# Product keys: quarter-wise weighting, f16 joins, and shares held as 32-bit words of two f16 parts

**Profile.** One profiled execution on the slowest core, in us unless ns is written; L12 is line 12 of the kernel. 1 busy time (PEld: TensorE's weight loads), 2 busy tenths in 40 slices (PEclk: granted clock), 3 DMA queues, 4 the chain that ended last, 5 costly groups with the idle time before them and its releaser, 6 DMA issues. The chain is left out here.

```text
span 1311.0 us, 22294 instructions
## 1 busy us (share of the span) xinstructions
PE 1044.9 (80%) x7129; PEld 666.4 (51%) x7129; DVE 1022.6 (78%) x3588; ACT 789.4 (60%) x1176; POOL 485.0 (37%) x462
## 2 busy tenths in 40 slices
PE   6579995698888799745698898877787659998986
PEld 2246772133333577311477777742222237777776
DVE  4648996766633999595999999628999689999981
ACT  4356776034456577534577777656655556777773
POOL 1337895100003699333032222216656502232221
PEclk9788997579999999976588998888988967988988
DMA  8000002522200000000000000000000000000001
GB/s 202 3 0 1 1 1 43 127 50 38 40 2 0 0 1 0 0 0 0 1 2 1 2 2 2 1 0 1 0 1 0 0 1 2 2 2 1 2 2 33
DMA packets 29354, 18.72 MB, mean 14 GB/s; under 512 B 2859, under 2 KB 28220, under 8 KB 29244
## 3 DMA queue, kind: packets, MB, share of 16 engines
q1 hardware_dynamic: 26072, 14.74, 5.4%
q10 hardware_dynamic: 3172, 2.62, 0.7%
HBM read 12.96 MB, written 4.19 MB: 13 GB/s over the span
## 5 line engine op out<-in xcount | busy, mean ns | idle before, releaser
L601 POOL TENSOR_TENSOR hl<-h,hcut 128x512 fp32r<-128x512 f32 x128 | 183.4, 1466 | 46.3 <-DVE hcut L131 46.3
L1792 PE MATMUL psum<-paired,onehot 128*64 128x64 f16 x2048 | 149.9, 325 | 23.4 <-issue 12.6
L1792 PEld LDWEIGHTS psum<-paired,onehot 128*64 128x64 f16 x2048 | 144.7, 241 | 41.0 <-issue 40.7
L1911 ACT ACTIVATE paired<-rows 64x2048 f16<-64x2048 f16 x64 | 122.2, 1909 | 38.3 <-DVE rows L2153 37.1
L993 ACT ACTIVATE P<-psum 128x1024 f32<-128x1024 f32 x64 | 65.5, 1024 | 100.7 <-PE psum L1040 100.7
L2021 POOL TENSOR_TENSOR WG<-WG,G 128x1024 f32<-128x1024 f32 x32 | 77.3, 2414 | 130.3 <-DVE share L2138 90.0
L131 DVE TENSOR_SCALAR hcut<-h 128x512 uint32<-128x512 uint32 x128 | 110.0, 899 | 0.0
L681 ACT ACTIVATE h<-psum,smallT 128x512 f32<-128x512 f32 x128 | 85.2, 688 | 38.3 <-PE psum L139 38.2
L1438 POOL TENSOR_TENSOR Bu<-Bs,dtu 128x512 f32<-128x512 f32 x64 | 82.0, 1287 | 59.1 <-ACT Bs L1542 49.5
L1802 PE MATMUL psum<-high_part_of,ident 128*128 128x256 f32 x256 | 91.7, 504 | 12.6 <-ACT high_part_of L1919 12.4
L1145 DVE TENSOR_REDUCE m<-psum 128x2 f32<-128x512 f32 x128 | 81.1, 683 | 24.1 <-PE psum L1019 21.7
(11 more groups left out here) (301 smaller groups left out, 2452.6 us busy)
## 6 DMA issues: line engine op xcount, KB each, us to landing
slots<-attention_parts SPq DMA_DIRECT2D x32, 96.0 KB
attention_parts<-parts ACTq DMA_DIRECT2D x18, 128.0 KB, 4.0
slots<-attention_parts SPq DMA_DIRECT2D x32, 64.0 KB
xin<-in_L_attn_a_x_dram SPq DMA_DIRECT2D x4, 256.0 KB, 4.4
w<-in_L_ffn_w_dram SPq DMA_DIRECT2D x1, 1024.0 KB, 5.8
key_out<-in_L_ffn_key_out_dram SPq DMA_DIRECT2D x2, 512.0 KB
slots<-attention_parts SPq DMA_DIRECT2D x32, 32.0 KB
out_dram<-xout SPq DMA_DIRECT2D x4, 256.0 KB, 2.8
```

The costliest lines, as they stand in the source:

```text
L601: e.tensor_tensor(hl[:, x % 4, s, :], h[:, x % 4, s, :], hcut[:, x % 4, s, :], ALU.subtract).then_inc(low_ready, 1)
L1792: mm = e.matmul(k.psum[h * LOW:(h + 1) * LOW, O0 + 2 * q + i // 8, i % 8 * 4 * HI:(i % 8 + 1) * 4 * HI], onehot[:, a, :, n], paired[:, :, ...
L1911: e.activation(paired[half, r, :, :, a * OW:(a + 1) * OW], rows[half, :, :, a * OW:(a + 1) * OW], ACT.Copy).then_inc(pairs_ready, 1)
```

**Timings so far.**

- median of 3 executions: 1321.07 us (1320.72 to 1325.89)
- the profiled execution's own time / its span: 1312.85 us / 1311.0 us
- mean granted clock of PE: 0.875
- PE busy: 1044.9 us (80%)
- DVE busy: 1022.6 us (78%)
- ACT busy: 789.4 us (60%)
- POOL busy: 485.0 us (37%)

**Reference program.**

```python
def _L1_ffn_ref(inputs, gamma, beta, w_q, keys, key_in, key_out):   # h=8 heads, nk=32, ne=1024 experts, k=8
    xn = (x - mu) * jax.lax.rsqrt(var + BN_EPS) * gamma + beta
    q = (xn @ w_q.T).reshape(b, n, 2, h, kd).transpose(2, 0, 1, 3, 4)
    sim = jnp.einsum('pbnhd,hkpd->pbnhk', q, keys)
    s, i = jax.lax.top_k(sim, k)
    sx, sy = (s[0], s[1])
    ix, iy = (i[0], i[1])
    all_scores = (sx[..., :, None] + sy[..., None, :]).reshape(b, n, h, k * k)
    all_idx = (ix[..., :, None] * nk + iy[..., None, :]).reshape(b, n, h, k * k)
    scores, pk = jax.lax.top_k(all_scores, k)
    idx = jnp.take_along_axis(all_idx, pk, axis=-1)
    w_down = key_in[idx]
    w_up = key_out[idx]
    o = jnp.einsum('bnd,bnhkd->bnhk', inputs, w_down)
    o = jax.nn.gelu(o, approximate=False) * jax.nn.softmax(scores, axis=-1)
    return jnp.einsum('bnhk,bnhkd->bnd', o, w_up)
```

**Patch.** A share becomes one 32-bit word of two f16 parts, scaled up by 2^15: `rows` is made in one f32 multiply of half as many elements, and `paired` is copied word by word. The part that is read out and joined is now the low one, in f16, against an f16 identity. POOL weighs by quarters, two of them before `keys`. ACT's calls are reordered (both `weights_out` of the first half before `numbers`; `split_out` before the gelus; `low_out_of(p, 1, 1)` before `exponentials`), the subtraction `shift` comes earlier on DVE, and `top_keys` is cut at 12 and 20 of 32 searches, not at 16 and 16.

```diff
+LOWER, HIGHER = 0, 1
+UP = 2.0 ** 15
-        rows = sb("rows", [128, 2, HI, 128], F16)
-        paired = sb("paired", [128, 2, 2, HI, 128], F16)
+        rows = sb("rows", [128, HI, 128])
+        paired = sb("paired", [128, 2, HI, 2 * 128], F16)
-        high_part_of = sb("high_part_of", [128, 2, 2, 16, HI])
+        low_part_of = sb("low_part_of", [128, 2, 2, 16, HI], F16)
+        ident16 = sb("ident16", [128, 128], F16)
...
+        def part_of_share(s):
+
+            return shareT[:, :].rearrange("p (n s) -> p s n", s=2)[:, s]
...
-                                              onehot[:, a, :, n], paired[:, :, :, :, a * OW + n].rearrange("p r s j -> p (r s j)"),
+                                              onehot[:, a, :, n], paired[:, :, :, :].rearrange("p r j (n s) -> p n r j s", s=2)[:, a * OW + n],
...
-                            mm = e.matmul(k.psum[:, O0 + 2 * q + b, :].rearrange("p (m s j) -> p s m j", s=2, j=HI)[:, 1], k.ident[:, :],
-                                          high_part_of[:, q, b, :, :], start=False, stop=True, skip_group_check=True)
+                            mm = e.matmul(k.psum[:, O0 + 2 * q + b, :].rearrange("p (m j s) -> p s m j", s=2, j=HI)[:, HIGHER], ident16[:, :],
+                                          low_part_of[:, q, b, :, :], start=False, stop=True, skip_group_check=True)
...
-                    wait(e, wg_ready, 2 * p + 2)
+                    wait(e, wg_ready, QUARTERS * (p + 1))
...
-                    e.activation(shareT[:, 0, :], k.bank[TB][:, 256:384], ACT.Copy).then_inc(turned_out_part, 1)
+                    e.activation(part_of_share(HIGHER), k.bank[TB][:, 256:384], ACT.Copy, scale=UP).then_inc(turned_out_part, 1)
...
-                    e.activation(paired[half, r, :, :, a * OW:(a + 1) * OW], rows[half, :, :, a * OW:(a + 1) * OW],
+                    e.activation(paired[half, r, :, :].bitcast(F32)[:, :, a * OW:(a + 1) * OW], rows[half, :, a * OW:(a + 1) * OW],
...
                 for p in range(PAIRS):
-                    high_out_of(p, 0, 0)
+                    low_out_of(p, 0, 0)
                     spread(p, 1, 1)
-                    high_out_of(p, 0, 1)
+                    low_out_of(p, 0, 1)
                     weights_out(p, 0, 0)
+                    weights_out(p, 0, 1)
                     if not last(p):
                         numbers(p + 1)
-                    weights_out(p, 0, 1)
                     if not last(p, 2):
                         sims_out(p + 2)
+                    low_out_of(p, 1, 0)
                     if not last(p):
                         positions(p + 1)
-                    high_out_of(p, 1, 0)
+                    low_out_of(p, 1, 1)
                     if not last(p):
                         exponentials(p + 1)
-                    high_out_of(p, 1, 1)
                     weights_out(p, 1, 0)
                     weights_out(p, 1, 1)
+                    if not last(p):
+                        split_out(p + 1)
+                        gelus(p + 1, (0,))
+                        turned_parts_out(p + 1)
+                        gelus(p + 1, (1,))
                     if not last(p, 3):
                         normalise(p + 3)
                     if not last(p):
-                        gelus(p + 1, (0, 1))
-                        split_out(p + 1)
-                        turned_parts_out(p + 1)
                         gelus(p + 1, (2, 3))
...
+                def weigh(p, q):
+
+                    quarter = slice(q * QW, (q + 1) * QW)
+                    if q == 0:
                         wait(e, a_used, gelu_use(p) + 4)
-                    elif not last(p):
+                    if q == 2 and not last(p):
                         wait(e, share_ready, p + 2)
-                    wait(e, w_out, QUARTERS * p + 2 * a + 2)
-                    e.tensor_tensor(WG[:, :, half], WG[:, :, half], G[:, p % 2, :, half], ALU.mult).then_inc(wg_ready, 1)
+                    wait(e, w_out, QUARTERS * p + q + 1)
+                    e.tensor_tensor(WG[:, :, quarter], WG[:, :, quarter], G[:, p % 2, :, quarter], ALU.mult).then_inc(wg_ready, 1)
...
                         sums(p + 1)
+                    weigh(p, 0)
+                    weigh(p, 1)
                     if not last(p):
                         keys(p + 1)
-                    weigh(p, 0)
-                    weigh(p, 1)
+                    weigh(p, 2)
+                    weigh(p, 3)
...
-                    e.tensor_tensor(shareT[:, 1, :], k.bank[TB][:, 256:384], shareT[:, 0, :], ALU.subtract).then_inc(low_share, 1)
+                    e.scalar_tensor_tensor(out=part_of_share(LOWER), in0=k.bank[TB][:, 256:384], scalar=UP, in1=part_of_share(HIGHER),
+                                           op0=ALU.mult, op1=ALU.subtract).then_inc(low_share, 1)
...
-                    e.tensor_tensor(rows[:, :, :, :], at_high[:, :, :].unsqueeze(1).broadcast_to([128, 2, HI, 128]),
-                                    across(shareT[:, :, :], HI), ALU.mult).then_inc(rows_ready, 1)
+                    e.tensor_tensor(rows[:, :, :], at_high[:, :, :], across(shareT[:, :].bitcast(F32), HI), ALU.mult).then_inc(rows_ready, 1)
...
                         top_numbers(p + 1, 0)
                         top_sums(p + 1)
+                        shift(p + 1)
                         top_numbers(p + 1, 1)
                         top_positions(p + 1)
                     if not last(p, 2):
-                        top_keys(p + 2, 0)
+                        top_keys(p + 2, 0, 12)
                     if not last(p):
                         pick(p + 1)
                         experts(p + 1)
                     if not last(p, 2):
-                        top_keys(p + 2, 1)
+                        top_keys(p + 2, 12, 32)
```

More of the change, by code:

```diff
@@ L1701, in product_keys @@
         lowT, highT = sb("lowT", [128, 128], F16), sb("highT", [128, 128], F16)
-        shareT = sb("shareT", [128, 2, 128], F16)
+        shareT = sb("shareT", [128, 2 * 128], F16)
         at_high = sb("at_high", [128, HI, 128], F16)
-        rows = sb("rows", [128, 2, HI, 128], F16)
-        paired = sb("paired", [128, 2, 2, HI, 128], F16)
+        rows = sb("rows", [128, HI, 128])
+        paired = sb("paired", [128, 2, HI, 2 * 128], F16)
         cleared, pairs_ready = sem("cleared"), sem("pairs_ready")
-        high_part_of = sb("high_part_of", [128, 2, 2, 16, HI])
+        low_part_of = sb("low_part_of", [128, 2, 2, 16, HI], F16)
+        ident16 = sb("ident16", [128, 128], F16)
         w_out = sem("w_out")
@@ L1719, in product_keys @@
         rows_ready, oh_ready, outer_mm, wg_ready, out_mm, x_done, settled, folded = sem("rows_ready"), sem("oh_ready"), sem("outer_mm"), sem("wg_ready"), sem("out_mm"), sem("x_done"), sem("settled"), sem("folded")
-        high_out, joined = sem("high_out"), sem("joined")
+        low_out, joined, ident_made = sem("low_out"), sem("joined"), sem("ident_made")
         def wait(e, s, v):
@@ L1799, in join @@
                     for q in range(2):
-                        wait(e, high_out, QUARTERS * p + 2 * a + q + 1)
+                        wait(e, low_out, QUARTERS * p + 2 * a + q + 1)
                         for b in range(2):
-                            mm = e.matmul(k.psum[:, O0 + 2 * q + b, :].rearrange("p (m s j) -> p s m j", s=2, j=HI)[:, 1], k.ident[:, :],
-                                          high_part_of[:, q, b, :, :], start=False, stop=True, skip_group_check=True)
+                            mm = e.matmul(k.psum[:, O0 + 2 * q + b, :].rearrange("p (m j s) -> p s m j", s=2, j=HI)[:, HIGHER], ident16[:, :],
+                                          low_part_of[:, q, b, :, :], start=False, stop=True, skip_group_check=True)
                         mm.then_inc(joined, 1)
@@ L1825, in _ @@
                 turn(0)
+                e.wait_ge(ident_made, 1)
                 for p in range(PAIRS):
@@ L1869, in gelus @@
                 def gelus(p, groups):
-                    wait(e, wg_ready, 2 * (p - 1))
+                    wait(e, wg_ready, QUARTERS * (p - 1))
                     for t in groups:
@@ L1910, in spread, with low_out_of @@
                     wait(e, outer_mm, QUARTERS * (p - 1) + 2 * a + 2)
-                    e.activation(paired[half, r, :, :, a * OW:(a + 1) * OW], rows[half, :, :, a * OW:(a + 1) * OW],
+                    e.activation(paired[half, r, :, :].bitcast(F32)[:, :, a * OW:(a + 1) * OW], rows[half, :, a * OW:(a + 1) * OW],
                                  ACT.Copy).then_inc(pairs_ready, 1)
-                def high_out_of(p, a, q):
+                def low_out_of(p, a, q):
                     n = QUARTERS * p + 2 * a + q
@@ L1918, in high_out_of @@
                     wait(e, joined, n - 1)
-                    e.activation(high_part_of[:, q, :, :, :],
-                                 k.psum[:, O0 + 2 * q:O0 + 2 * q + 2, :].rearrange("p b (m s j) -> p s b m j", s=2, j=HI)[:, 0],
```

(47 more changed lines are left out.)

**Estimate beforehand.** The prediction took DVE to set the pace where the change acts. Its terms, 12 (lowT wait) + 9 (shift) + 6 (pick compare) - 3 (collisions) + 14 (ends) = 38 us saved, gave 1283 us, 1268 to 1305 in 8 of 10 cases.

**Effect.** Run time went down by 3.0%.

The changed kernel takes 1280.43 us (median of 4, 1275.88 to 1283.43) against 1320.89 us (median of 4, 1310.43 to 1325.89); the ratio is 0.9701, 95% interval 0.9635 to 0.9766. A second set of runs gave 1281.59 us against 1317.36 us, ratio 0.9751 (0.9703 to 0.9799).

A forecast was written before the change was run, and what follows sets the result against it.

The forecast's parts named there:

- The sum of the steady pairs: DVE over the steady pairs: 12 us from the lowT wait, 9 from the shift, 6 from the pick compare, less 3.
- the first compare of `pick`: On DVE, 1095 ns against 507 for a like multiply; POOL's quarters done sooner should save most of 0.59 us, 6 in all.
- The collision: POOL's last quarters newly meeting DVE's next compare, claimed to take back about 3 us.
- the lowT term: DVE's wait for ACT's lowT copy, mostly closed: about 0.9 us a pair over 14 pairs, so 12 us.
- the earlier split and the longer second part of the searches should close most of the lowT wait: The cause given for DVE's shorter wait for ACT's lowT copy, about 0.9 us a pair, 12 us.
- DVE sets the pace: Where the change acts, DVE has hardly a gap except the lowT wait, 2.08 us in the pair shown.
- The copies and joins: Halved ACT copies and shrunk PE joins, several us a pair, mostly become idle time; count fully only where no search hides them.
- its other side: Two POOL quarters ahead of candidate keys delay DVE's pick up to 2.4 us a pair, 34 us; 1335 us; slower given 0.05.
- Shift against POOL: DVE's shift, 941 ns on average, put before POOL's weighing should lose 0.67 us, 9 us in all.
- The ends: First and last pairs of both stages, where savings are bare: 14 us in all.
- The first pairs: The first pair of each stage was to save 2 us.

**Why the prediction was right in the sum and wrong in one of its causes.**

The forecast was 1283 us with 1268 to 1305 as its range; 1280.43 and, in a second set, 1281.59 us were measured.

**Main cause.** The gain needs ACT's new order and the 32-bit words with their quick copies and f16 joins together. With the words but the old order, a pair runs round a ring: DVE finds the numbers, ACT waits for them ahead of copying out the second quarter's weights, PE waits for that copy before its last quarter, ACT does two table loads (1.28 us each) ahead of copying that quarter's low part, then join, gelu matmuls, split and turn follow, and DVE waits for the turned parts, the last of which is lowT. ACT's new order cuts the ring in two places: the copy stands ahead of the wait for the numbers, the low part ahead of the table loads. A kernel with the words, f16 joins and early shift but the old ACT order took 1314.9 us, ratio 0.9975 to the kernel before; the same with three calls on ACT moved took 1286.2 us, ratio 0.9797 (on another chip; by the ratios the moves are worth some 23 us). The other half does not carry it either: the new order on all engines without words and f16 joins took 1302.1 us, ratio 0.9885.

The kernel before has the old order of calls, but not the whole ring. Its weight loads for the `outer` matmuls wait 0.3 us in the whole span for ACT's copy, against 21.0 with the words and early shift, and ACT waits 10.9 us for the numbers, against 42.0 (kernel before first; busy us, mean ns, idle before, then us, times, longest):

```profile
L1792 PEld LDWEIGHTS psum<-paired,onehot 128*64 128x64 f16 x2048 | 144.7, 241 | 41.0 <-issue 40.7 <-ACT WG L1928 0.3
L1802 PEld LDWEIGHTS psum<-paired,onehot 128*64 128x64 f16 x2048 | 120.9, 208 | 50.2 <-ACT WG L1939 21.0 <-DVE onehot L2175 15.8 <-issue 13.0
```

```profile
ACT topf L1879 <- DVE topi L2073: 10.9, 7, 3.2
ACT topf L1890 <- DVE topi L2086: 42.0, 16, 4.9
```

What ACT's timeline shows there is the ring's last leg, from the table loads to lowT (start us, us):

```profile
1122.97 1.28 ACT L1890 ACT_TABLE_LOAD   x1
...
1124.60 1.28 ACT L1891 ACT_TABLE_LOAD   x1
1125.89 0.60 ACT L1919 ACTIVATE high_part_of<-psum 128x512 f32<-128x512 f32 x1
...
1131.49 0.28 ACT L1904 ACTIVATE lowT<-psum 128x128 f16<-128x128 f32 x1
```

What ACT's moves alone would do to the kernel before was not tried. Undone one at a time in the changed kernel, whose steady pairs take 26.6 us, ACT's three moves make them 27.7, the words and joins 27.3, the keys behind two quarters with the early shift 27.1, the early split with the 12/20 cut 27.1. So ACT's order weighs most in the steady pairs, the words and joins as much in the whole time, since they shorten the last pairs too. These prices add up to 2.7 us, more than the 1.6 us by which the pairs shrank: the parts depend on each other.

**The sum of the steady pairs: right.** It had 12 us for DVE's wait for lowT, 9 for the shift that POOL holds up, 6 for the first compare of `pick` and 3 back for new collisions, 24 in all. Over the whole span the lowT wait fell from 13.8 to 3.7 us, the shift from 16.6 to 7.2, the first pick compare from 15.4 to 7.9, and `at_high` rose from 21.5 to 26.9: 10.1 + 9.4 + 7.5 - 5.4 = 21.6 us. The fourteen pairs fell by 22.4. The lines of both spans, before and after:

```profile
DVE shareT L2144 <- ACT lowT L1904: 13.8, 12, 2.3
DVE shareT L2165 <- ACT lowT L1915: 3.7, 4, 1.3
```

```profile
L2094 DVE TENSOR_TENSOR shifted<-best 128x128 f32<-128x128 f32 x16 | 16.6, 1034 | 0.0
L2115 DVE TENSOR_TENSOR shifted<-best 128x128 f32<-128x128 f32 x16 | 7.2, 449 | 0.5
L2102 DVE TENSOR_TENSOR hit<-number,posf 128x672 f16<-128x672 f16 x16 | 15.4, 960 | 2.9 <-ACT posf L1885 2.9
L2123 DVE TENSOR_TENSOR hit<-number,posf 128x672 f16<-128x672 f16 x16 | 7.9, 497 | 3.8 <-ACT posf L1896 3.2 <-POOL cand_key L2010 0.6
L2149 DVE TENSOR_TENSOR at_high<-number,highT 128x2048 f16<-128x2048 f16 x16 | 21.5, 1346 | 0.0
L2171 DVE TENSOR_TENSOR at_high<-number,highT 128x2048 f16<-128x2048 f16 x16 | 26.9, 1682 | 0.0
```

The collision was undersized: in nearly every pair `at_high` takes 1.68 us, not 1.22, while POOL's last quarter runs. That the lowT term came near its 12 us is luck: the wait went, but not by what the term put it down to.

**The step that failed: "the earlier split and the longer second part of the searches should close most of the lowT wait".** With the two undone in the changed kernel that wait was 4.5 us over the span, against 3.7; with the two kept and ACT's three other moves undone it was 16.7. So the moves of `weights_out` and of the two low parts of the second half close it, and the prediction had named none of them; they were undone together, so their shares are not known. Undoing the split and the cut still cost some 9 us (1290.98 us against 1281.59): in its profile `at_high` took 3.3 us more, the shift 2.3, the wait 0.8, so what shows is mostly new meetings of DVE and POOL.

**"DVE sets the pace" holds for the changed kernel, and fails with the words in the old order.** In the changed kernel a steady pair is 26.3 us, hardly with a gap on DVE (busy for 127.8 of 131.7 us in five pairs). With the words and joins in the old order DVE's savings were no savings: taking the shift from 1874 to 290 ns gave nothing (1308.5 to 1314.9 us), because the lowT wait rose from 17.1 to 41.0 us. DVE was merely busy inside the ring's slack. So the terms were not independent: with the words in the change, they could be added only because ACT's new order was in it too. Whether the early shift alone would pay in the kernel before was not tried.

**The copies and joins: right that alone they pay only at the ends.** Alone they gave 1308.5 us, ratio 0.9949, with pairs of 28.8 us against 28.2, and 5.7 us less from the last `at_high` to the end. But they are needed in the steady pairs too: the new order without them took 1302.1 us, where the pick waited 13.2 us for POOL's candidate keys, the danger that the prediction had named as its other side (two quarters ahead of the keys on POOL); with them it waits 0.6. The 1335 us put on that side do not follow from its own 34 us, which make 1317 on top of 1283; the rest was left to a lower granted clock, which did not come (0.874 after, 0.875 before).

**Shift against POOL: right, and shown.** The prediction put the shift ahead of POOL's weighing to free it. With late shift and keys first the changed kernel took 1292.6 us, and the shift was busy 15.1 us, not 7.2. In the kernel of words and f16 joins alone the shift ended 0.15 us behind the end of POOL's weighing (1121.87 against 1121.72 us). The Trainium skill, page "SBUF — State Buffer", section "SBUF: two separate sides", says that DVE and GpSimd share a port pair as an exclusive lock, held for the whole instruction, which bites, among other cases, when a DVE operation has two SBUF inputs and the GpSimd one reads SBUF. The trace agrees for the shift, whose two inputs are parts of `best`: it ends 0.15 us behind the weighing. The position searches are not held: the last of them in that pair, beside the weighing, take 0.17 us each, and their mean in the second stage is 173 ns before and 172 ns after.

**The ends.** The prediction put the last pairs at 5 us a stage; from the last `at_high` to the last copy of the stage they fell from 30.70 to 25.54 and from 30.79 to 23.90 us, 5.2 and 6.9. The first pairs were to give 2 us a stage, and this term failed. The stretch from a stage's first square to its first `at_high` grew instead, from 38.37 to 39.20 and from 36.27 to 38.50 us, since the first pair's searches now wait for both halves of the scores (5.29 us against 3.59 in the second stage); the first distance between two pairs gave it back (30.21 to 27.94 and 31.23 to 27.93 us), but that is already in the 22.4 us above. So the ends gave some 9 us (12.1 - 3.1), not 14.

**What to carry to other kernels.**

Before adding up waits of the busiest engine, follow one wait backwards through the order of calls on the other engines: if it comes back to the same engine, there is a ring, and shortening what lies in its slack may give nothing, as the early shift did here. In an engine's queue, put what another engine needs (a buffer to be freed, a part to be joined) ahead of what waits on a late result, and ahead of table loads. When two halves of a change each gain little, try both before dropping either.

**What was not expected of the hardware.**

- The `outer` matmuls, of the same shape, became faster: 325 to 288 ns mean and 149.9 to 123.1 us in all, with the two f16 parts of a word side by side in the moving operand. The words alone show it (289 ns), the order alone does not (324 ns). What in the read makes the difference was not tried.
- A multiply into 2048 f32 words takes DVE 2292 ns, as one into 4096 f16 values did.
- An f16 join is hardly shorter than one record of the f32 join (455 ns mean in the changed kernel and 507 with the words alone, against 504): what it saves is half of the records, 128 for 256.
- PE ran slower in the ring as well. In the kernel of words and early shift, behind PE's wait of 3.77 us and around that of 2.50 us the granted clock was 0.50, the 1.2 GHz level, and 32 gelu matmuls took 3.68 us; in a later stretch, which PE filled, it was 1.00, the 2.4 GHz level, and as many took 1.97 us. The busy times by stretch (length, then PE, PEld, DVE, ACT, POOL, granted clock, DMA share, GB/s):

```profile
1092.00:1099.00 7.00, 3.96 (x38) 2.10 (x39) 6.83 (x41) 5.93 (x9) 3.00 (x5) 0.50 0.01 2
1099.00:1103.00 4.00, 3.62 (x33) 3.22 (x32) 3.03 (x24) 2.01 (x4) 2.29 (x1) 0.53 0.00 0
1104.00:1112.00 8.00, 8.00 (x106) 6.58 (x104) 7.11 (x5) 5.12 (x10) 0.00 (x0) 1.00 0.01 2
```
